# Routed FFN: top four by max and match instructions, weights through TensorE into one DRAM table

**Profile.** One profiled execution on the slowest core, in us unless ns is written; L12 is line 12 of the kernel. 1 busy time (PEld: TensorE's weight loads), 2 busy tenths in 40 slices (PEclk: granted clock), 3 DMA queues, 4 the chain that ended last, 5 costly groups with the idle time before them and its releaser, 6 DMA issues.

```text
span 1398.1 us, 19151 instructions
## 1 busy us (share of the span) xinstructions
PE 1164.5 (83%) x6852; PEld 913.2 (65%) x6852; DVE 777.2 (56%) x1180; ACT 547.9 (39%) x983; POOL 689.7 (49%) x462
## 2 busy tenths in 40 slices
PE   2699878999679999845775799899779976699998
PEld 2577656777567887634554577678557744587876
DVE  6546564323358878888998546542735646132333
ACT  4256433333244443322223256443337632233332
POOL 0657245666334354434774657222267605466664
PEclk9779979999889999966987779989869988799999
DMA  3730113444201001000000730011190021344442
GB/s 115 202 93 2 32 56 100 107 116 110 88 19 59 33 30 42 0 34 0 1 0 4 209 89 2 23 42 61 51 250 2 2 61 34 97 110 114 108 111 75
DMA packets 43048, 93.85 MB, mean 67 GB/s; under 512 B 7222, under 2 KB 14390, under 8 KB 42598
## 3 DMA queue, kind: packets, MB, share of 16 engines
q1 hardware_dynamic: 42981, 92.96, 24.2%
HBM read 78.95 MB, written 15.24 MB: 67 GB/s over the span
## 4 chain that ended last, share of the span: by engine, by line
PE 65%; DVE 20%; DMA 5%; issue 3%; ACT 3%; POOL 3%; SPq 1%; POOLq 0%; DVEq 0%; ACTq 0%
PE PS L327 14%; PE PS L329 13%; PE PS L328 13%; PE PS L991 7%; PE PS L1004 4%; PE PS L974 4%; PE PS L1187 2%; PE PS L1012 2%; DVE AF L312 2%; PE PS L982 2%; DVE AF L306 1%; DVE AF L307 1%; DVE AF L314 1%; DVE AR L1516 1%; DVE h_tok L1286 1%
## 5 line engine op out<-in xcount | busy, mean ns | idle before, releaser
L327 PE MATMUL PS<-h_hi_t,AR 128*128 128x512 f32 x624 | 264.0, 423 | 87.3 <-POOL AR L521 42.8
L328 PE MATMUL PS<-h_lo_t,AR 128*128 128x512 f32 x624 | 259.2, 415 | 0.0
L329 PE MATMUL PS<-h_hi_t,AR 128*128 128x512 f32 x624 | 259.1, 415 | 0.0
L528 POOL TENSOR_TENSOR AF<-AF 128x512 f32<-128x512 f32 x90 | 153.4, 1704 | 195.9 <-DVE AF L1501 174.3
L1501 DVE TENSOR_TENSOR AF<-AF,PS 128x512 f32<-128x512 f32 x122 | 83.7, 686 | 286.1 <-ACT AF L761 285.4
L501 POOL TENSOR_TENSOR AR<-AF,col 96x1024 fp32r<-96x1024 f32 x96 | 183.4, 1914 | 84.9 <-PE PS L991 84.9
L521 POOL TENSOR_TENSOR AR<-AF,AR 128x256 fp32r<-128x256 f32 (+1 forms) x122 | 140.8, 1156 | 144.2 <-ACT AR L750 120.0
L327 PEld LDWEIGHTS PS<-h_hi_t,AR 128*128 128x128 f32 x624 | 125.6, 201 | 125.3 <-issue 58.1
L1389 DVE TENSOR_REDUCE AF<-PS 128x8 f32<-128x1024 f32 x96 | 117.6, 1225 | 123.9 <-PE PS L974 123.9
L761 ACT ACTIVATE AF<-PS 128x512 f32<-128x512 f32 x122 | 72.6, 595 | 214.3 <-PE PS L329 214.1
L327 PE MATMUL PS<-AR 128*128 128x512 f32 x308 | 127.7, 415 | 21.6 <-DVE AR L1516 13.4
(11 more groups left out here) (175 smaller groups left out, 1836.8 us busy)
## 6 DMA issues: line engine op xcount, KB each, us to landing
AF<-cw_rows SPq DMA_DIRECT2D x45, 512.0 KB
AF<-in_ffn_w SPq DMA_DIRECT2D x53, 256.0 KB, 6.4
turned<-AF SPq DMA_DIRECT2D x24, 512.0 KB, 7.2
AF<-turned SPq DMA_DIRECT2D x36, 256.0 KB, 6.0
AR<-turned SPq DMA_DIRECT2D x36, 256.0 KB, 5.8
AF<-in_ffn_w SPq DMA_DIRECT2D x53, 128.0 KB, 2.0
AF<-in_gqa_w SPq DMA_DIRECT2D x8, 640.0 KB, 4.8
AF<-in_rope_w SPq DMA_DIRECT2D x3, 1152.0 KB, 5.2
```

Of the source, the lines that this page charges most:

```text
L327: pe.matmul(dst, wh, mh, start=start and i == 0, stop=False)
L328: pe.matmul(dst, wh, ml, start=False, stop=False)
L329: last = pe.matmul(dst, wl, mh, start=False, stop=stop and i == len(sides) - 1)
L528: pool.tensor_tensor(g_t[:, u, :], g_t[:, u, :], cw_t[:, s, half(u)], ALU.mult).then_inc(g_cw, 1)
```

**Old kernel.**

- median of 3 runs: 1407.16 us (1402.56 to 1417.39)
- profiled execution: 1399.91 us, span 1398.1 us, mean granted clock 0.907
- TensorE busy: 1164.5 us (83%)
- VectorE, ScalarE, GpSimd busy: 777.2, 547.9, 689.7 us
- layer 0's FFN, chunks: 187 to 370 us
- layer 3's FFN, chunks: 1150 to 1390 us
- steady stretch, 260 to 280 us: TensorE busy 20.00 us, 87 matmuls, clock 1.00
- 16x128 transposes of the logits, 8 (L1073): 0.67 us in the chain
- ScalarE's copy of 16x1024 out of PSUM (L779): 1.02 us
- one 128x2048 comparison on VectorE (L1440, L1447, L1452): 3.37 to 3.39 us
- GpSimd's low part, 128x256 (L521), beside such a comparison: 2.78 us
- the same with VectorE idle: 0.73 us
- GpSimd's `route` on 128x512 (L528): 1.67 to 1.74 us, 3.18 us beside a comparison

**Task.**

```python
# layer 0: softmax router; each token takes its 4 best experts, weights normalised over them,
# then the 4 experts (x 4/5) and the shared FFN (x 1/5) are added
p   = softmax(x @ w_router)                      # [T, 16]
w   = top4(p); w = w / w.sum(-1)
y   = sum_e w_e * (silu(x @ we1[e]) * (x @ we3[e])) @ we2[e]  * 4/5  +  shared(x) * 1/5
# layer 3: sigmoid scores, the 2 best of 4 groups, then the 4 best experts in them
s   = sigmoid(x @ gate_w.T)
w   = top4(s masked to the 2 best groups); w = w / w.sum(-1)
y   = sum_e w_e * (silu(x @ W1[e]) * (x @ W3[e])) @ W2[e]     +  shared(x)
```

**Patch.**

- The four largest values of a token come from the eight-largest instruction (`max`) and are marked by `match_replace`, one of each for each of the 8 token blocks. The five passes over 128x2048 elements are gone.
- The weights are transposed on TensorE (8 transposes into the PSUM banks 4 and 5) between chunk 1 and chunk 2, copied out by ScalarE into `r_lgT` and written to DRAM by one transfer as a table of 16 x 1024. TensorE waits for that copy before chunk 2.
- A chunk's block of `cw_t` is read straight from that table, with one transfer for each expert in it (two halves if there is one).
- The shared chunks (0 to 3 in layer 0, 0 and 1 in layer 3) are not multiplied on GpSimd. In layer 0 the factor 1/5 goes into `gate`. In layer 3, chunk 2 holds 96 shared rows, which a memset sets to 1, and 32 rows of expert 0.
- The three constant transfers into `cw_rows` at the kernel's start are gone.

```diff
 # SyncE
-                    sp.wait_ge(cw_ok, k + 1)
-                    for a in range(4):
-                        for n2 in range(2):
-                            o = 32 * a + E * n2
-                            sp.dma_start(cw_tab[fi].rearrange("e (y n a j) -> a n e y j", n=2, a=4, j=32)[a, n2],
-                                         r_T[o:o + E, :].rearrange("p (y j) -> p y j", j=32)).then_inc(cw_tb, 16)
-                    sp.wait_ge(cw_tb, 128 * (k + 1))
-                    sp.dma_start(cw_rows[fi][first:first + E * e_rows, :].rearrange("(e r) t -> e r t", r=e_rows),
-                                 cw_tab[fi].unsqueeze(1).to_broadcast([E, e_rows, T])).then_inc(cw_wr, 16)
+                    sp.wait_ge(cw_row, k + 1)
+                    sp.dma_start(cw_tab[fi], r_lgT[0:E, :]).then_inc(cw_wr, 16)
                     sp.wait_ge(cw_wr, 16 * (k + 1))
+                    for c in range(c0, 4):
+                        cw_load(c)
+                    for c in range(4, n):
+                        w_load(c, c % 2, False)
+                        cw_load(c)
+                    return
...
+                    # in cw_load(c)
+                    for lo, hi, e in spans:
+                        sp.dma_start(cw_t[lo:hi, c % 2, :],
+                                     cw_tab[fi][e:e + 1, :].to_broadcast([hi - lo, T])).then_inc(cw_in[c % 2], 16)
 # GpSimd
-                    if routed:
+                    if by_weight:
                         route(c, s, i, 0)
                     if not last:
                         split(c + 1, 1 - s, slice(0, 2 * D), w13_hi, w13_lo)
-                    if routed:
+                    if by_weight:
                         route(c, s, i, 1)
...
+                if fi == 3:
+                    pool.memset(cw_t[0:96, 0, :], 1.0).then_inc(cw_one, 1)
+                    pool.wait_ge(cw_one, 1)
 # ScalarE
+                    if routed and c == 2:
+                        act.wait_ge(cw_turn, 1 if fi == 0 else 2)
+                        act.activation(r_lgT[0:E, :], PS[0:E, 4:6, :].rearrange("p a b -> p (a b)"),
+                                       ACT.Copy).then_inc(cw_row, 1)
 # TensorE
+                    if FFN_ROUTED[fi] and c == 2:
+                        pe.wait_ge(cw_ok, ri + 1)
+                        pe.wait_ge(gm, 2 * (cb + 1) + 1)
+                        for j in range(2 * NT):
+                            tr = pe.transpose(PS[0:E, 4 + j // NT, j % NT * P:j % NT * P + P], r_m[:, j, :], ident[:])
+                        tr.then_inc(cw_turn, 1)
+                        pe.wait_ge(cw_row, ri + 1)
 # VectorE
+            def largest(vals):
+
+                for n in range(2 * NT):
+                    i = dve.max(r_top[:, n, :], vals[:, n, :])
+                link(i)
+                link(dve.memset(r_top[:, :, TOPK:8], -1.0))
+
+            def marked(vals):
+
+                for n in range(2 * NT):
+                    i = dve.match_replace(r_sel[:, n, :], r_top[:, n, :], vals[:, n, :], -1.0)
+                link(i)
+
+            def route_sums():
+
+                link(dve.scalar_tensor_tensor(r_m, r_sel, 0.0, r_ex, ALU.is_lt, ALU.mult))
+                link(dve.tensor_reduce(r_s, r_m, AX_X, ALU.add))
...
                     if routed:
-                        above(vals, E)
+                        largest(vals)
                     gate(0, 1, True)
                     g_rest(0, 0)
                     if routed:
-                        equal(vals, E)
+                        marked(vals)
+                        route_sums()
                     gate(1, 0, False)
                     g_rest(0, 1)
                     if routed:
-                        earlier(E)
+                        route_weights(fi)
                     gate(1, 1, False)
                     g_rest(1, 0)
-                    if routed:
-                        before(E)
-                        chosen(E, TOPK, r_sel)
-                        route_weights(fi)
```

More of the change, by code:

```diff
@@ L59 @@
 CHUNK_BASE = [0, 20, 28, 36]
-ROUTED_BASE = {0: 0, 3: 20}
+WEIGHED_FROM = {0: 4, 3: 2}
+ROUTED_BASE = {0: 0, 3: 16}
 ROW_BLOCK = 16
@@ L63 @@
 SHARED_ROWS = {0: 32, 3: 22}
+SHARED_SCALE = {0: 1.0 / (TOPK + 1), 3: 1.0}
 def build(nc, x_t, ctx_t, pos_rows, mask_row, mask_col, rope_w, rope_b, router_w, ffn_w0, ffn_w1,
@@ L84, in build @@
         PS = ctx.enter_context(nc.psum_tensor("PS", [P, 8, 512], F32))
-        cw_rows = {f: nc.dram_tensor(f"cw_rows{f}", [FFN_CHUNKS[f] * 8, T], F32, kind="Internal").ap()
-                   for f in (0, 3)}
         cw_tab = {f: nc.dram_tensor(f"cw_tab{f}", [E, T], F32, kind="Internal").ap() for f in (0, 3)}
@@ L111, in build @@
         ctx_raw = h_tok[:, 0:4, :].rearrange("p a b -> p (a b)")
-        shared_c = sb("shared_c", [32, 2, 64])
         RSZ = 8 * T + 4 * 1024 + 2 * RW
@@ L163, in build @@
         qs = f(2 * 3 * 32).rearrange("p (s i n) -> p s i n", s=2, i=3)
-        r_T = f(P)
+        r_top = f(2 * NT * 8).rearrange("p (n e) -> p n e", e=8)
         r_lgT = f(T)
@@ L232, in build @@
         r_pr, r_ev = sem("r_pr"), sem("r_ev")
-        r_mm, r_sub, r_act, cw_ok, cw_tb, cw_wr, cw_sh = (
-            sem(n) for n in ("r_mm", "r_sub", "r_act", "cw_ok", "cw_tb", "cw_wr", "cw_sh"))
+        r_mm, r_sub, r_act, cw_ok, cw_turn, cw_row, cw_wr, cw_one = (
+            sem(n) for n in ("r_mm", "r_sub", "r_act", "cw_ok", "cw_turn", "cw_row", "cw_wr", "cw_one"))
         q_step = sem("q_step")
@@ L283, in unit, with weighed, peeled @@
             return w // 4, w % 4 // 2, w % 2
+        def weighed(fi, c):
+            return FFN_ROUTED[fi] and c >= WEIGHED_FROM[fi]
+        def peeled(fi):
+            return WEIGHED_FROM[fi] + 2 if FFN_ROUTED[fi] else 2
         def chain(eng, sem_, done=0):
@@ L343, in _ @@
             sp.dma_start(mcol8[:], mask_col).then_inc(s_const, 16)
[L344 to L348, removed]
             def rope_moves(a, p):
@@ L388, in w_load, with cw_load @@
                     sp.dma_start(w_raw[:, s, 2 * D:FW], src[:, 2 * D:FW]).then_inc(w2_in[s], 16)
[L390 to L398, removed]
+                def cw_load(c):
+                    c0, first_row, e_rows = WEIGHED_FROM[fi], SHARED_ROWS[fi], ROWS_PER_EXPERT[fi]
+                    blocks = {}
+                    for r_ in range(8):
+                        e = (8 * c + r_ - first_row) // e_rows
+                        if 0 <= e < E:
+                            blocks.setdefault(e, []).append(r_)
+                    spans = [(ROW_BLOCK * r_[0], ROW_BLOCK * r_[-1] + ROW_BLOCK, e) for e, r_ in blocks.items()]
+                    if len(spans) == 1:
+                        lo, hi, e = spans[0]
+                        spans = [(lo, (lo + hi) // 2, e), ((lo + hi) // 2, hi, e)]
+                    if c - c0 >= 2:
+                        sp.wait_ge(g_cw, 2 * (rb + c - c0) - 2)
+                    for lo, hi, e in spans:
+                        sp.dma_start(cw_t[lo:hi, c % 2, :],
+                                     cw_tab[fi][e:e + 1, :].to_broadcast([hi - lo, T])).then_inc(cw_in[c % 2], 16)
@@ L400, in ffn_loads @@
                 for c in range(2):
                     w_load(c, c, True)
-                done = 2
                 if routed:
[L404 to L408, removed]
+                    k, c0 = (0 if fi == 0 else 1), WEIGHED_FROM[fi]
                     for c in range(2, 4):
                         w_load(c, c % 2, False)
-                        if fi == 0:
-                            cw_load(c, c % 2, cw_src(c), False)
-                    k, e_rows, first = (0 if fi == 0 else 1), ROWS_PER_EXPERT[fi], SHARED_ROWS[fi]
-                    sp.wait_ge(cw_ok, k + 1)
-                    for a in range(4):
-                        for n2 in range(2):
-                            o = 32 * a + E * n2
-                            sp.dma_start(cw_tab[fi].rearrange("e (y n a j) -> a n e y j", n=2, a=4, j=32)[a, n2],
-                                         r_T[o:o + E, :].rearrange("p (y j) -> p y j", j=32)).then_inc(cw_tb, 16)
-                    if fi == 0:
-                        w_load(4, 0, False)
-                    sp.wait_ge(cw_tb, 128 * (k + 1))
-                    sp.dma_start(cw_rows[fi][first:first + E * e_rows, :].rearrange("(e r) t -> e r t", r=e_rows),
-                                 cw_tab[fi].unsqueeze(1).to_broadcast([E, e_rows, T])).then_inc(cw_wr, 16)
-                    sp.wait_ge(cw_wr, 16 * (k + 1))
[L426 to L433, removed]
@@ L434, in ffn_loads @@
+                    sp.wait_ge(cw_row, k + 1)
+                    sp.dma_start(cw_tab[fi], r_lgT[0:E, :]).then_inc(cw_wr, 16)
+                    sp.wait_ge(cw_wr, 16 * (k + 1))
+                    for c in range(c0, 4):
[4 more added lines that the diff above has]
+                    return
                 loop_end, tail = pairs(n)
-                with sp.Fori(done // 2, loop_end) as i:
+                with sp.Fori(1, loop_end) as i:
@@ L436, in ffn_loads @@
```

(69 more changed lines are left out.)

**Predicted.** The prediction took TensorE to bound both routed FFNs in their steady stretch; 23 us in layer 3 and 11 in layer 0 summed to 34 less, 1373 us, and it forecast 1374 us, range 1364 to 1385.

**Outcome.** Faster: a run takes 3.0% less time than it did.

The median fell from 1407.16 us (1402.56 to 1417.39) to 1359.46 us (1358.17 to 1360.24): the ratio is 0.9697, with a 95% interval of 0.9654 to 0.974. The profiled execution took 1359.46 us, its span 1357.8 us, 40.3 us less than the span before. That ratio is nearer 1 than the quotient of these two medians, which is 0.966.

The account below looks back on a forecast made before the run.

Parts of the forecast that it names:

- the steady chunks: Both routed FFNs, steady stretch: TensorE-bound, 36 matmuls a chunk in 8.3 us, left alone by the change.
- the stops of 3.3 us: TensorE standing still before chunk 1 in layer 3, and the same stop in layer 0 at 193.05; forecast to go.
- the wait of 17.2 us: TensorE before chunk 3 of layer 3, put down to eight small writes, row copy and read back: 1.8, 4.0, 7.3 us.
- reads of single table rows: Slower case, every routed chunk waiting for weights: 1 us more on 39 chunks, 1412 us; slower by over 1%: 0.02.
- Layer 3, 23 us forecast: Layer 3: chunk 3 starts at about 1176, just behind the end of chunk 2, 23 us earlier.
- The write of the table and the first reads: Layer 3, before GpSimd gets its weights at 1173: write about 2.5 us with its issue, read of 32 partitions about 3.5.
- the slow stretch behind the long wait: Layer 3, after the wait before chunk 3: a second slow-clock stretch that may go too, no size given.
- The new stop: TensorE bubble in each routed layer: transposes 0.7, copy 1.0, hand-overs, together 2.7 us.
- lower the clock: The new bubble more likely drops the clock and costs 2.5 us in each layer.
- Layer 0, 11 us forecast: Layer 0: four chunks at 8.3 us and one 2.7 us bubble from 193.1 give 229 for chunk 5, 11 us earlier.
- the stop before chunk 1: Layer 3: GpSimd's shared-weight multiply delays low weights; 3.3 us stop plus 12 matmuls at 0.43 us go, about 5.5 us.
- the slowdown of GpSimd beside the wide passes: GpSimd's slowdown beside VectorE's wide passes goes with them; no size given.

**Why the prediction was right in direction and too small in size.**

The main cause is the removal of the five wide passes (four comparisons and a reduction) on VectorE. Put back alone into the changed kernel they cost 24.4 us of the 41.0 that the two routed stages gained; taken away alone in the kernel before they gave 24.3 us. They made the routing weights late (in layer 3 ready 29.8 us after the logits' transposes in the kernel before, 15.8 with the passes alone replaced, 12.5 in the changed kernel), and they slowed GpSimd beside them. The way through DRAM put back alone cost 5.7 us, the multiplies of the shared chunks 4.7 us. The 6 us that are left over are lost only when these two are put back together, which cost 16.7 us.

- **Sign and mechanism.** A clearly faster kernel was forecast, with the steady chunks untouched at 8.3 us and the gain in the waits of the first ones. The trace after has it so: the stops of 3.3 us and the wait of 17.2 us are gone, and from 220 to 340 us TensorE is busy for 20.00 of every 20 us, with 87 or 88 matmuls. So no chunk there waited for its reads of single table rows, by which the forecast let the kernel end slower if they crawled.
- **The size.** 34 us were summed up and 1374 us forecast, at least 1364; it was 1359.46 us, below the range. Part of this miss is the base: the kernel before was 6 to 8 us faster in its later runs than the 1407.16 us that the forecast started from. The two stages gained 41.0 us.
- **Layer 3, 23 us forecast, 27.5 measured.** Chunk 3 was to start at 1176, on the clock of the kernel before, 27 us after the logits' transposes. No wait stands before it in the trace after: it starts at 1161.85, one chunk behind chunk 2 and 25.4 us after them, for 50.3 before. That is 24.9 us. The write of the table and the first reads, put at 6 us, took 4.6 us from the issue of the write to GpSimd's first multiply. The rest of the gain is the slow stretch behind the long wait: matmuls at 0.43 us (the lower clock, 1.2 GHz) between 1199.56 and 1205.5 before, at 0.23 us after. The forecast named it but left it out of the sum: 13 matmuls of 0.2 us are 2.6 us.
- **The new stop, 2.7 us forecast, 2.1 measured in each layer,** and it did not lower the clock, which the forecast had called likely: 1.0 us are the transposes, and the copy leaves TensorE idle for 1.1 us only.
- **Layer 0, 11 us forecast, 13.5 measured.** Chunk 5 starts at 229.35, that is 41.9 us after the logits' transposes for 53.7 before: 11.8. Another 1.4 us lie at the end of the layer, where the last matmuls took 0.43 us before and 0.23 after. That is not a sure gain of the change: it came and went among the experiments, behind the same wait of 2.4 us.
- **The step that failed is whose cost it was.** The forecast put the wait of 17.2 us down to the eight writes, the copy and the read back, for a DMA ended it, and the stop before chunk 1 to GpSimd's multiply of a shared chunk. With the old transfers put back alone TensorE waited 8.4 us at that place; with only the wide passes replaced in the kernel before, the transfers and the shared multiplies both kept, 14.9. The wait's end was set by two things in a row, the making of the weights and their transfer, and a row names only the last. With the multiplies put back alone the stop before chunk 1 was 1.4 us and not 3.3, at the full clock, so that stop was worth 1.4 us a layer and not 5.5. The multiply took 3.18 us beside a comparison and 1.29 without it. The forecast did name the slowdown of GpSimd beside the wide passes, but gave it no term. That the sum came near is no proof of its parts: the change removes all of them at once.
- **Free time on VectorE.** The forecast gave VectorE's work no term, as if off the path it cost nothing. A comparison of 128x1024 elements in each chunk brought the changed kernel to 1403.08 us, which is the time before the change; a reduction that kept VectorE busy equally long left it at 1363.68 us with a span of 1358.1. The engine had time; GpSimd beside it had not. The Trainium skill, SBUF — State Buffer, section "Who interferes with whom", states that a VectorE instruction with two inputs in SBUF contends with a GpSimd instruction that reads SBUF, and that `tensor_reduce` never does on this chip. The traces agree: 1.70 us for 0.73 beside the comparison, 0.74 beside the reduction.

What is open: the wide passes were not put back together with only one of the other two parts; what decides the clock at the end of layer 0; and each stage was read from one profiled execution.

**What to carry to other kernels.**

When a wait is ended by a DMA, look for when its data were ready and price both pieces; the transfer may be the smaller part, as here, where the old one cost 5.7 us of 41 by itself and 12.0 beside the shared multiplies. Work on VectorE that reads two operands in SBUF is not free where GpSimd has a part in the critical loop, even if VectorE idles half the time (one comparison a chunk cost 39.9 us here): choose instructions with one input (eight `max` ran beside GpSimd's multiply, which kept its 1.29 us, and 41 reductions cost 0.3 us), or put them where GpSimd is idle. To learn what a removed piece was worth, put it back alone into the new kernel and take it alone out of the old one; here both gave 24 us. Measure it by stage: the whole time also holds what the untouched phases vary by, 13 us in one run here. And put pairs back too: two parts that cost 10.4 us one by one cost 16.7 us together.

**What the runs showed of the hardware that was not expected.**

- VectorE and GpSimd took turns and did not share: the comparison of 128x1024 took 1.22 us alone; begun during a multiply of GpSimd it ended 2.31 us after its start, the multiply kept its 1.67 us, and GpSimd's next instruction grew from 0.73 to 1.70 us, by about the time that the comparison still needed (1.11 us). The Trainium skill, SBUF — State Buffer, section "SBUF: two separate sides", calls the shared pair of ports "an exclusive lock, not a bandwidth split"; these three durations fit that.
- The selection itself is cheap in the new form: eight `max` instructions took 0.70 us together, and each `match_replace` 0.16 us, 1.2 us for the eight with their loads, in the place of 2.28 to 3.39 us for each of the five passes.
- A stop of 1.1 us on TensorE, and one of 1.4 us, left the granted clock at 2.4 GHz; after idle times of 3.3, 7.4, 8.1, 8.4 and 14.9 us the next matmuls ran at 1.2 GHz. After 2.4 us, at the end of layer 0, both were seen: 2.4 GHz in the changed kernel, 1.2 GHz with the shared multiplies put back.
